# Fused cross-attention and FP4 feed-forward on eight cores: how Q is doubled, loads ordered and the last steps arranged

### What is the reference?

```python
x = x + xattn(layernorm(x), ctx, mask)   # 16 heads of 16, 512 queries, 1024 keys, width 256
x = x + ffn(layernorm(x))                # gate, up: 256 -> 704; down: 704 -> 256
# xattn: q, k, v = proj + bias; softmax(q k^T / 4, masked) v; output projection + bias
# ffn: h = silu(gate) * up; every linear takes both of its operands through this:
def fp4_quant_dequant(x):                # blocks of 16 along the last dimension
    scale = max(max(abs(block)) / 6, 1e-12)
    return nearest_of(0, .5, 1, 1.5, 2, 3, 4, 6; abs(block / scale)) * sign * scale
```

### Which lines change?

Q of heads 8 to 15, and all Q of the second half of the queries, is projected in natural rows into tqh and tql, and eight DMAs on the SyncE queue double it into qh and ql. Only the first Q keeps the doubled weights (wq2). Loads of ctx, wk, wq, wv and the first weight pieces change queue and order. The first two V tiles are projected behind the first scores and copied behind the first exponentials. Slots in the loop and the steps of VectorE move; the turning and down projection of tile 1 go behind the loop; the last output step is one call, not two; tile 2 is centred and rounded before tile 3. The mask is looked at later.

```diff
-    BEHIND_QK = {0: ("v", 2), 1: ("v", 3), 3: ("k", 1), 4: ("nk", 1, 0), 5: ("nk", 1, 1), 6: ("nq", 1, 0), 7: ("bc", 1, 0),
-                 8: ("xt",), 10: ("nq", 0, 1), 11: ("bc", 0, 1), 12: ("nq", 1, 1), 13: ("bc", 1, 1), 18: ("op", 0), 19: ("fl",),
-                 22: ("tq", 0), 25: ("tq", 1), 28: ("th", 0, 0), 29: ("dn", 0), 31: ("th", 1, 0)}
-    BEHIND_PV = {1: ("k", 0), 2: ("v", 4), 3: ("v", 5), 4: ("q", 1, 0), 5: ("v", 6), 6: ("v", 7), 8: ("q", 0, 1), 10: ("q", 1, 1),
+    BEHIND_QK = {0: ("v", 2), 1: ("v", 3), 3: ("v", 5), 4: ("nk", 1, 0), 5: ("nk", 1, 1), 6: ("v", 7), 7: ("bc", 1, 0),
+                 8: ("q", 0, 1), 9: ("nq", 0, 1), 10: ("bc", 0, 1), 11: ("nq", 1, 1), 12: ("bc", 1, 1), 18: ("op", 0),
+                 22: ("tq", 0), 25: ("tq", 1), 28: ("th", 0, 0), 29: ("dn", 0), 30: ("fl",)}
+    BEHIND_PV = {1: ("k", 0), 2: ("v", 4), 3: ("k", 1), 4: ("q", 1, 0), 5: ("v", 6), 6: ("nq", 1, 0), 7: ("xt",), 10: ("q", 1, 1),
                  13: ("bo",), 18: ("op", 1), 22: ("gu", 0, 0), 23: ("gu", 0, 1), 24: ("gu", 0, 2), 25: ("gu", 1, 0),
-                 26: ("gu", 1, 1), 27: ("gu", 1, 2), 28: ("th", 0, 1), 31: ("th", 1, 1), 32: ("dn", 1)}
+                 26: ("gu", 1, 1), 27: ("gu", 1, 2), 28: ("th", 0, 1)}
+    AFTER = [("th", 1, 0), ("th", 1, 1), ("dn", 1)]
...
+            def spread_q(m, hf):
+                sp.wait_ge(q_rest, NA + MT * hf + m)
+                for a in range(NA):
+                    g = NA * m + a
+                    for dst, src in ((qh, tqh), (ql, tql)):
+                        for s in range(2):
+                            sp.dma_start(dst[s:P:2, hf, g, :].bitcast(f32), src[64 * a:64 * a + 64, :].bitcast(f32)).then_inc(qs_loaded[hf][g], 16)
+
             load(xres[:, 0:2, :].rearrange("p t d -> p (t d)"), io["x"][0], x_loaded[0])
-            for half in range(2):
-                for c in range(DC):
-                    load(cT[:, half, c, :], io["ctx"][half, c], ctx_loaded[half][c])
+            load(cT[:, 0, 0, :], io["ctx"][0, 0], ctx_loaded[0][0])
+            load(wq2[:], io["w_q2"], wq2_loaded)
+            load(cT[:, 1, 0, :], io["ctx"][1, 0], ctx_loaded[1][0])
+            load(wgu_raw[:, 0, :], io["w_gate_up"][0], wgu_loaded[0])
             spread_k(0, 0)
+            load(wk[:, 1, :], io["w_k"][1], wk_loaded[1])
+            load(wgu_raw[:, 1, :], io["w_gate_up"][1], wgu_loaded[1])
+            load(wq[:].rearrange("p m n -> p (m n)"), io["w_q"], wq_loaded)
             spread_k(0, 1)
-            for k in range(NWP):
+            for k in range(2, NWP):
                 load(wgu_raw[:, k, :], io["w_gate_up"][k], wgu_loaded[k])
-            load(wq[:, 1, :], io["w_q"][1], wq_loaded[1])
             load(xres[:, 2:4, :].rearrange("p t d -> p (t d)"), io["x"][1], x_loaded[1])
             spread_k(1, 0)
             spread_k(1, 1)
+            spread_q(1, 0)
             load(wo[:], io["w_o"], wo_loaded)
             for k in range(NDP):
                 load(wd_raw[:, k, :], io["w_down"][k], wd_loaded[k])
+            spread_q(0, 1)
+            spread_q(1, 1)
...
             load(wk[:, 0, :], io["w_k"][0], wk_loaded[0])
-            load(wq[:, 0, :], io["w_q"][0], wq_loaded[0])
+            for half in range(2):
+                load(cT[:, half, 1, :], io["ctx"][half, 1], ctx_loaded[half][1])
             load(wv[:].rearrange("p c n -> p (c n)"), io["w_v"], wv_loaded)
-            load(wk[:, 1, :], io["w_k"][1], wk_loaded[1])
...
-                    n = 2 * (MT * hf + m)
-                    for a in range(NA):
-                        nc.scalar.activation(qh[:, hf, NA * m + a, :], bankM[:, QH * a:QH * (a + 1)], ACT.Identity,
-                                             bias=bq_of(m, a)).then_inc(q_high, 1)
-                    act.wait_ge(q_high, n + 2)
-                    nc.scalar.activation(qsq[:], qh[:, hf, NA * m:NA * (m + 1), :].bitcast(f32), ACT.Square).then_inc(q_squared, 1)
+                    n = MT * hf + m
+                    if n > 1:
+                        for g in range(NA * (n - 1) % G, NA * (n - 1) % G + NA):
+                            act.wait_ge(qs_loaded[(n - 1) // MT][g], 64)
+                    nc.scalar.activation(tqh[:], bankM[:, 0:QH], ACT.Identity, bias=bq_of(m)).then_inc(q_high, 1)
+                    act.wait_ge(q_high, NA + n)
+                    nc.scalar.activation(qsq[:, 0, :], tqh[:].bitcast(f32), ACT.Square).then_inc(q_squared, 1)
...
-            for kt in range(2):
-                act.wait_ge(v_filled, kt + 1)
-                keep_v(kt, V_BANK[kt]).then_inc(v_kept, 1)
...
+                    if t == 0:
+                        act.wait_ge(v_filled, p + 1)
+                        keep_v(p, V_BANK[p]).then_inc(v_kept, 1)
...
-                if t in (9, 11, 14, 17):
-                    u = (9, 11, 14, 17).index(t)
+                if t in (15, 17, 19, 21):
+                    u = (15, 17, 19, 21).index(t)
...
+            def q0_high(bank, a):
+                nc.vector.tensor_scalar(qh[:, 0, a, :], bank, bq2_of(a), None, ALU.add).then_inc(q_high, 1)
+
+            def q0_rest(bank, a):
+                dve.wait_ge(q_high, a + 1)
+                nc.vector.scalar_tensor_tensor(ql[:, 0, a, :], bank, bq2_of(a), qh[:, 0, a, :].bitcast(f32), ALU.add, ALU.subtract).then_inc(q_rest, 1)
 
             def keep_q_rest(m, hf):
-                n = 2 * (MT * hf + m)
-                dve.wait_ge(q_high, n + 2)
-                for a in range(NA):
-                    q_rest_of(bankM[:, QH * a:QH * (a + 1)], m, hf, a).then_inc(q_rest, 1)
-                dve.wait_ge(q_rest, n + 2)
+                n = MT * hf + m
+                dve.wait_ge(q_high, NA + n)
+                if n > 1:
+                    for g in range(NA * (n - 1) % G, NA * (n - 1) % G + NA):
+                        dve.wait_ge(qs_loaded[(n - 1) // MT][g], 64)
+                nc.vector.scalar_tensor_tensor(tql[:], bankM[:, 0:QH], bq_of(m), tqh[:].bitcast(f32), ALU.add, ALU.subtract).then_inc(q_rest, 1)
+                dve.wait_ge(q_rest, NA + n)
                 dve.sem_inc(beside_free, 1)
...
             peak_beside(("nk", 0, 0))
+            weight((0,), 0, 1)
             dve.wait_ge(q0_filled, 1)
-            nc.vector.tensor_scalar(qh[:, 0, 0, :], score[:, 2, 0:QH], bq_of(0, 0), None, ALU.add).then_inc(q_high, 1)
-            dve.wait_ge(q_high, 1)
-            q_rest_of(score[:, 2, 0:QH], 0, 0, 0).then_inc(q_rest, 1)
+            q0_high(score[:, 2, 0:QH], 0)
+            q0_rest(score[:, 2, 0:QH], 0)
             dve.wait_ge(o_zeroed, 1)
             dve.wait_ge(q0_filled, 2)
-            nc.vector.tensor_scalar(qh[:, 0, 1, :], o_ps[:, 0:QH], bq_of(0, 1), None, ALU.add).then_inc(q_high, 1)
+            q0_high(o_ps[:, 0:QH], 1)
             dve.wait_ge(nk01_filled, 1)
             nc.vector.tensor_reduce(peak_k[:, 0, 1:2], score[0:HM, 3, :], AX.X, ALU.max).then_inc(nk01_taken, 1)
             peak_beside(("nq", 0, 0))
             spread(0, 0)
+            k_rest_of(score[:, 5, :], 0, 1)
             shifts(0, 0)
-            dve.wait_ge(q_high, 2)
-            q_rest_of(o_ps[:, 0:QH], 0, 0, 1).then_inc(q_rest, 1)
-            k_rest_of(score[:, 5, :], 0, 1)
-
-            weight((0, 1), 0, 3)
-            weight((0, 1), 3, 5)
+            q0_rest(o_ps[:, 0:QH], 1)
+            weight((1,), 0, 1)
+
+            weight((0, 1), 1, 5)
             k_rest_of(bankM[:], 1, 0)
-            weight((0, 1), 5, 7)
+            weight((0, 1), 5, 8)
             k_rest_of(bankM[:], 1, 1)
-            weight((0, 1), 7, 8)
+            weight((0, 1), 8, 9)
             peak_beside(("nk", 1, 0))
+            keep_q_rest(1, 0)
+            weight((0, 1), 9, 10)
+            peak_beside(("nk", 1, 1))
             normalise(1)
-            keep_q_rest(1, 0)
-            peak_beside(("nk", 1, 1))
-            scaled(1)
-            weight((0, 1), 8, 9)
             peak_beside(("nq", 1, 0))
             spread(1, 0)
+            scaled(1)
+            weight((2, 3), 0, 2)
             shifts(1, 0)
-            weight((0, 1), 9, 10)
+            weight((2, 3), 2, 3)
+            keep_q_rest(0, 1)
             o_step(0, 0)
-            weight((2, 3), 0, 3)
-            keep_q_rest(0, 1)
-            weight((2, 3), 3, 4)
             peak_beside(("nq", 0, 1))
             spread(0, 1)
+            weight((2, 3), 3, 4)
+            shifts(0, 1)
+            weight((2, 3), 4, 6)
             keep_q_rest(1, 1)
-            shifts(0, 1)
-            weight((2, 3), 4, 5)
             peak_beside(("nq", 1, 1))
             spread(1, 1)
-            weight((2, 3), 5, 6)
+            weight((2, 3), 6, 8)
             shifts(1, 1)
+            weight((2, 3), 8, 9)
             bias_row()
-            weight((2, 3), 6, 8)
+            weight((2, 3), 9, 10)
+            weight((4, 5), 0, 4)
             o_step(1, 0)
-            weight((2, 3), 8, 9)
-            flag_inputs()
             project(0)
             project(1)
-            flag_out()
```

(93 more changed lines are left out.)

3 lines of the change are left out of this document (removed).

### What does the profiler show before the change?

The page is one execution under the profiler, slowest core; times in us unless marked ns, Lnnn a source line. Parts: engine busy times, 40 slices in busy tenths (PEclk is TensorE's granted clock), DMA queues, the critical chain, the costliest instruction groups (busy, mean ns, idle before and its releaser), DMA issues.

```text
span 187.8 us, 3347 instructions; the slowest of 8 cores (182.2 to 187.8 us)
## 1 busy us (share of the span) xinstructions
PE 142.9 (76%) x1306; PEld 78.4 (42%) x1306; DVE 115.8 (62%) x294; ACT 96.8 (52%) x137; POOL 13.0 (7%) x36
## 2 busy tenths in 40 slices
PE   7897691889799678868859886697999319878291
PEld 2244540536466344534434442244656104436270
DVE  1337118625756935768899669758934690799700
ACT  3052564256797989999785575058390101222010
POOL 3200000002000000650400000000000400000000
PEclk9999999589999999999999999579999855999758
DMA  5942596505840033000000000000000000000001
GB/s 147 244 114 53 114 216 199 118 0 119 320 158 0 3 112 112 3 0 3 0 0 3 0 5 0 0 0 3 0 30 3 28 2 0 0 2 0 28 7 33
DMA packets 5045, 10.24 MB, mean 55 GB/s; under 512 B 672, under 2 KB 1440, under 8 KB 5024
## 3 DMA queue, kind: packets, MB, share of 16 engines
q1 hardware_dynamic: 4448, 9.18, 17.5%
q10 hardware_dynamic: 576, 0.79, 1.8%
HBM read 7.34 MB, written 0.52 MB: 42 GB/s over the span
## 4 chain that ended last, share of the span: by engine, by line
PE 39%; DVE 33%; ACT 9%; DMA 8%; issue 5%; SPq 2%; POOL 1%; DVEq 0%; ACTq 0%; POOLq 0%
PE bankM L879 20%; PE score L879 11%; PE o_ps L879 6%; ACT prob L428 6%; DMA cT<-ctx 4%; DMA wgu_raw<-w_gate_up 3%; DVE qsc L494 2%; DVE wsc L494 2%; DVE wgu_raw L500 2%; DVE hid L678 2%; DVE hid L677 1%; DVE hid L508 1%; DVE hid L506 1%; DVE hid L500 1%; DVE qt L504 1%
## 5 line engine op out<-in xcount | busy, mean ns | idle before, releaser
L428 ACT ACTIVATE prob<-score,bsh 128x1024 f32<-128x1024 f32 x64 | 68.0, 1120 | 9.5 <-PE score L879 9.5
L879 PE MATMUL o_ps<-prob,v_aug 128*17 128x256 f32 x512 | 34.8, 385 | 1.8 <-ACT prob L428 1.6
L879 PE MATMUL score<-qh,kS 32*128 32x256 f32 x256 | 20.9, 338 | 3.9 <-ACT prob L428 3.1
L879 PEld LDWEIGHTS score<-qh,kS 32*128 32x128 f32 x256 | 12.8, 190 | 19.7 <-ACT prob L428 10.1
L879 PEld LDWEIGHTS o_ps<-prob,v_aug 128*17 128x17 f32 x512 | 12.7, 97 | 14.0 <-issue 3.5
L879 PE MATMUL bankM<-wguT,xqT 128*128 128x512 f32 (+1 forms) x28 | 14.8, 656 | 4.7 <-DVE hid L678 4.2
L879 PE MATMUL score<-ql,kS 32*128 32x256 f32 x256 | 17.4, 284 | 0.0
L879 PEld LDWEIGHTS score<-ql,kS 32*128 32x128 f32 x256 | 13.1, 193 | 0.0
L879 PE MATMUL bankM<-wv,cT 128*128 128x256 f32 x24 | 7.6, 446 | 5.6 <-DVEq L568 5.6
L879 PE MATMUL bankM<-wdT,hqT 128*128 128x256 f32 (+1 forms) x36 | 10.7, 448 | 0.8 <-DVE wdT L536 0.8
L879 PE MATMUL score<-wguT,xqT 128*128 128x512 f32 (+1 forms) x20 | 9.9, 648 | 0.6 <-ACT xqT L373 0.6
(11 more groups left out here) (178 smaller groups left out, 223.6 us busy)
## 6 DMA issues: line engine op xcount, KB each, us to landing
mask_in<-mask SPq DMA_DIRECT2D x4, 512.0 KB, 6.1
wgu_raw<-w_gate_up SPq DMA_DIRECT2D x4, 352.0 KB, 6.6
cT<-ctx SPq DMA_DIRECT2D x4, 256.0 KB, 7.8
kS<-th SPq DMA_DIRECT2D x8, 128.0 KB, 2.3
kS<-tl SPq DMA_DIRECT2D x8, 128.0 KB, 2.4
wd_raw<-w_down SPq DMA_DIRECT2D x2, 384.0 KB, 6.0
xres<-x SPq DMA_DIRECT2D x2, 256.0 KB, 7.0
out<-xq SPq DMA_DIRECT2D x4, 128.0 KB, 1.7
```

What stands on the lines that cost most here:

```text
L428: nc.scalar.activation(prob[:, t % NPROB, 2 * p:2 * p + 2, :], score[:, u:u + 2, :], ACT.Exp, scale=SCALE, bias=bsh[:, hf, m, 2 * a + p:2 ...
L879: return nc.tensor.matmul(out, lhsT, rhs, start=start, stop=stop, skip_group_check=shared)
```

### What were the times without the change?

| what | value |
|---|---|
| time, median of 3 runs | 189.51 us (189.01 to 189.82) |
| profiled execution, its own time | 189.5 us |
| span of its slowest core (core 5) | 187.8 us |
| busy: TensorE, VectorE, ScalarE | 142.9, 115.8, 96.8 us |
| 64 exponentials, busy | 68.0 us, 1120 ns each |
| first exponential starts, last starts | 21.0 us, 139.6 us |
| DMA | 10.24 MB, 55 GB/s mean |

### What was expected?

Bound by a chain of loads and small steps before the sets, then ScalarE starved, later engines alternating, VectorE rounding last. 189.5 - 2 - 6 + 3 - 2 = 182.5 us, taken as 183.0 us, range 178.5 to 188.5.

### Did it help?

The edit saved 5.1% of the run time.

The changed kernel takes 180.34 us (median of 4 runs, 179.41 to 180.92) beside 189.66 us for the kernel before: a ratio of 0.9494, 95% interval 0.9423 to 0.9566, or 9.3 us less.

The account below looks back on a forecast made before the run.

Parts of the forecast that it names:

- The loads: First sets: weights loaded earlier take away most of VectorE's 7.40 us and TensorE's 4.93 us waits, about 6 us gained.
- Q in natural rows: Set 8 and the Q of set 10: eight small transfers per later Q half bring about 3 us of lateness, lost.
- The start: Before the first exponential: without the copies of two V tiles ahead of it, only the shifts hold it, about 2 us gained.
- The end: Last output step to turning of tile 2: one output step, tile 2 rounded without tile 3 between, about 2 us saved.
- a rival that ended at 191.5 us: Late first weight piece, and doubled Q holding set 8 and set 10 4 to 5 us each, outweigh gains; slower: 0.12.

### Why was the prediction right or wrong?

The time was forecast at 183.0 us and measured at 180.34 us against 189.66 us, ratio 0.9494 (0.9423 to 0.9566). Direction and range held, but of the four terms one had the wrong sign, one was more than twice too large in this kernel, one was too small, and their errors cancelled in part.

**What made the kernel faster.** No single part did; three parts share the gain. The new order of slots and steps, with its start and its end but with the old loads and the old Q, had a ratio of 0.9792 to the kernel before; with Q in natural rows added 0.9591; with the loads added as well, which is the whole change, 0.9494. At 190 us these steps are 3.9, 3.8 and 1.8 us. Added the other way round, the loads first and then Q (0.9792, 0.9652, 0.9494), they are 3.9, 2.7 and 3.0 us. The largest piece that stands by itself, without help from the rest, is the earlier loads: alone in the kernel before they had a ratio of 0.9713, 5.5 us. Next is the end: alone it had 0.9846, 2.9 us. The start alone had 0.9947, 1.0 us; by these best estimates end and start together are as much as the whole new order brought, which leaves nothing for the slots moved within the loop; these were not tried alone.

**The loads (forecast: 6 us, as VectorE's wait for weights delays the K remainder and TensorE behind it).** The mechanism is shown for the moved loads taken together; they were not moved one by one. An output step is VectorE's work on a finished group of eight of the 32 sets, so there are four, behind set 7, 15, 23 and 31. With the loads alone changed, TensorE's longest wait for the remainder, at its weight load on the slowest core, fell from 5.4 to 1.1 us, the stretch from the first exponential to the first output step fell from 35.5 to 30.2 us in the mean of the cores, and the kernel gained 5.5 us. A part of that is TensorE's granted clock, which averaged 0.98 instead of 0.92 over this stretch; on the one core where it did not rise the stretch still fell by 4.8 us. But in the changed kernel the loads are worth less: with them put back it took 182.66 us beside 190.50 us, which makes them worth 1.8 us, and not clear of zero, as the two intervals overlap (0.9535 to 0.9646 and 0.9423 to 0.9566); in the new order with the old Q they brought 2.7 us. So in this kernel the term of 6 us was two to three times too large. The same stretch is 44.8 us with the order alone and 37.9 us in the changed kernel, so the new order puts more into these first sets than the loads give back: by itself it lengthens them by 9.3 us (44.8 beside 35.5 us), of which 2.7 us are only an earlier start. A part of that is the first Q of the second half of the queries, which now stands ahead of the first output step; the rest was not taken apart.

**Q in natural rows (forecast: 3 us lost, as eight transfers of 0.58 us each make set 8 and the next Q late).** Put alone into the kernel before, it cost 2.8 us by the ratio of 1.0149 (medians 193.10 beside 190.49 us), and ScalarE stood 3.2 to 5.7 us before the next Q's copy for the transfers. In the changed kernel the sign turned: with the old Q put back the ratio to the kernel before was 0.9652 against 0.9494 with the rows, 3.0 us more (medians 184.43 beside 190.50 us). This is the step of the prediction that failed: "Set 8 and the Q of set 10 may come about 3 us late in all, which is lost". It priced the transfers at the places that Q had in the kernel before, and left out that the change moves VectorE's output step and three weight steps out from between Q's copy and Q's remainder. The transfers then started 1.0 us after the copy began, not 3.5 us, and the wait at the next Q was 1.4 to 2.1 us over the cores. What was left is the shorter chain through projection, copy and square, 1.97 instead of 3.41 us in the Q half that was read. The prediction named these savings and gave them no price. That the place of the remainder in VectorE's list is what turned the sign is read from these two traces; no run moved it alone.

**When and where a transfer is issued.** The Trainium skill, "DMA: Bandwidth & Descriptors", section "Rules for kernel authors", says to issue a DMA early and to wait for its semaphore late, so that the fixed part of its cost is overlapped. The runs fit this, though other steps moved with it: the same eight transfers for a Q half came with a loss of 2.8 us where 3.5 us went by before they were issued, and with a gain of 3.0 us where it was 1.0 us. The same section of the Trainium skill says that spreading DMAs over several issuing queues brings no bandwidth and saves only issue time. This case's traces agree, with half of the context moved from the SyncE queue to the ScalarE queue: over the first 10 us of the slowest core the transfers moved 197 GB/s before and 200 GB/s after; what changed was which of them landed first.

**The start (forecast: 2 us).** The first exponential came 1.6 us earlier in the mean of the cores. Copying the V tiles later takes 2.8 us from between the shifts and it (3.04 to 0.24 us in the mean of the cores), and 1.2 us of that is lost as the shifts come later, mostly with the new loads: with the old ones put back into the changed kernel the first exponential is 0.9 us earlier. The start alone in the kernel before had a ratio of 0.9947, with an interval that touches 1.

**The end (forecast: 2 us).** The 2.3 us between the last output step and the turning of tile 2 are as forecast. Missed were 2.1 us between the third and the last output step: the prediction called tile 1's turning and down projection hidden behind the loop and gave their leaving it no price. With the end alone changed this stretch fell by 1.5 us, and the kernel gained 2.9 us (0.9783 to 0.9910, so 1.7 to 4.1 us), not 2. This term of the sum was the one that was too small. But a part of these 2.1 and 1.5 us is the clock that TensorE was granted: before, the stretch took 30.3 us on the core with 2.4 GHz throughout (1.00), and 32.9 to 33.0 us on the four with a mean of 0.90. Between cores of a like clock the end alone takes 0.6 to 0.8 us off it, and the whole change about 1.7 us (31.8 us at 0.95 before, 30.1 us at 0.94 in the changed kernel).

**Why the total came out near.** Up to the third output step the forecast had 2 + 6 - 3 = 5 us, and that step came 4.8 us earlier (103.70 beside 108.47 us), by terms that were not 2, 6 and -3 in this kernel. What lies beyond it is 5.2 us of mean span instead of 2: 2.1 and 2.3 us as said, and 0.8 us to the end, which was not taken apart. So the nearness of 183.0 to 180.34 us is in part luck. The prediction also had a rival that ended at 191.5 us, by a first weight piece that lands late and by two waits of 4 to 5 us for the doubled Q. Two such waits against 10 us of gains leave 187.5 to 189.5 us, so it needed the weight piece too, to which it gave no price. In the changed kernel VectorE took up that piece on the slowest core without a wait, and the wait at the second Q was 1.4 to 2.1 us.

**A first reading of the traces that fell.** Between the first and the second output step ScalarE's busy time and the stretch shrank by the same 5 us, and three mask looks had left it. Moving the looks alone in the kernel before gave 0.9974 (0.9941 to 1.0007), and putting them back in the changed kernel gave 179.67 us, no slower. With the new order alone this stretch is 3.9 us shorter and the one ahead of it 9.3 us longer: work, a Q half among it, has moved over the boundary. The same holds for a window of fixed times: from 30 to 40 us ScalarE is busy 6.85 us on the slowest core instead of 1.91 us, but from 20 to 60 us it is 25.98 beside 25.55 us.

### What carries over to other kernels?

Terms read from the trace of the kernel before are prices at the old places. Where a change also moves the steps around an operation, price it at the new place: how long after its input is there it is issued, and how many slots later its output is needed. And take a stretch that became shorter as a gain only when its neighbours did not become longer: work that moves over a boundary looks like work that went away. Last, before two stretches are compared, read the granted clock of each core in them, and compare cores at a like clock.

### What was not expected of the hardware?

The list of DMA issues of the changed kernel (count, KB each, median us from issue to landing):

```profile
kS<-th SPq DMA_DIRECT2D x8, 128.0 KB, 2.3
kS<-tl SPq DMA_DIRECT2D x8, 128.0 KB, 2.4
qh<-tqh SPq DMA_DIRECT2D x12, 64.0 KB, 2.0
ql<-tql SPq DMA_DIRECT2D x12, 64.0 KB, 2.0
```

Half of the bytes made a transfer only 0.3 to 0.4 us quicker to land, and no quicker to issue: on the SyncE queue two of 64 KB took 1.21 us (core 5), and one of 128 KB, of K, took 0.58 us in both kernels. So between these two sizes the number of transfers sets the cost more than their bytes: the eight of a Q half held the queue for 4.8 us (59.49 to 64.34 us on core 5), and from its issue the last needs another 2 us to land (the median).
